# A selective-scan layer on one core: tiles of four states by 32 channels, with C's product shared by VectorE and GpSimd

## The chip, the cores and the metric

The kernel runs on one core of a Trainium2 chip. The metric is the device time of one execution in microseconds (us); less is better. In the text DVE is VectorE, ACT is ScalarE, POOL is GpSimd, PE is TensorE and SP is SyncE, which here only issues DMAs. All five run their own instruction streams and meet at semaphores.

## The reference

For 16 sequences of 512 tokens with 512 features, all in float32:

```python
xn = layernorm(x)                                  # no affine part
xz = einsum('bld,ed->bel', xn, W_in)               # 2 x 1024 channels
x, z = split(xz)
x = silu(causal_conv4(x) + conv_b)                 # depthwise, this is u
dt_r, B, C = split(x @ W_x.T, [32, 48])            # 32 + 16 + 16 columns
delta = softplus(dt_r @ W_dt.T + dt_bias)          # 1024 channels
for t in tokens:                                   # per channel d, state n
    state = state * exp(delta*A) + (delta*u) * B   # A = -exp(A_log)
    y[d] = sum_n state[d, n] * C[n]
y = (y + D*u) * silu(z)
s = (y @ H) @ W_out.T                              # H: 1024-point Hadamard
g = silu(sum_r xn @ factors[r] / sqrt(8) + bias)
out = x_in + s * g
```

The recurrence is 1024 channels x 16 states for each sequence: 128 rows of 128 partitions by 512 tokens, 2048 over the 16 sequences.

## The kernel before

**Tiles.** A tile of the recurrence is 128 channels of one state on the partitions, 512 tokens along the row. One sequence has 8 channel tiles x 16 states = 128 scans, done in 32 steps of four scans (`STEPS`, `HALF`): step s does state s // 2 and half s % 2 of the channel tiles. For each scan ACT writes `decay = exp(a * delta)` into one of three PSUM banks (L514), POOL writes `dbu = dtu * b_rep` for two scans at a time (L714, both operands in SBUF; `b_rep` is one row of B copied to all partitions by a DMA), and DVE does the scan (L810), with `h` in SBUF.

**C and the sum over states.** Token-major C is a per-partition scalar only when tokens lie on the partitions. So PE turns `h` by 128x128 transposes (L302, four for each of four token blocks of a step) into `ht`, and DVE multiplies by the C column and adds to `acc` (L829, or L823 for the first state), four instructions of 128x512 a step. The sum over states thus lies on DVE, and y has to be turned back at the end (L390).

**Side work.** All that is not the recurrence is laid beside it by tables of due times (`X_TILE`, `Z_TILE`, `FFN`, `OUT`, `AT`), in units of a step, which each engine's loop goes through in eighths (`ticks`, `sides`, `round_`). While sequence t is scanned, the next one's x tiles (PE L326, ACT L544 and L554, DVE taps L871), its x_dbl (PE L337) and delta (PE L359, ACT L582 to L603, POOL L728, DVE L889) are made, and the previous one's z tiles (PE L374, DVE L907), ffn (PE L403) and output (PE L418, DVE L952, POOL L754). The queue of each engine is in order. Rounds 2 to 13 are a hardware loop (`Fori`) and the rest is written out.

**Prologue and end.** Before the first scan the first sequence goes through all of its side work, and the weights are prepared: H is folded into W_out (PE L461, ACT L666, DVE butterflies L989) and the factors are added (DVE L976).

Of the kernel before, what the change touches and what calls it, by code (L numbers as in the profile page):

```python
# [7 lines left out]
F32 = mybir.dt.float32  # L8
ALU = mybir.AluOpType
# [3 lines left out]
P = 128  # L13
# [9 lines left out]
HALF = DT // 2  # L23
STEPS = 2 * NS
SCANS = HALF * STEPS
MACS = TT * STEPS
# [4 lines left out]
X_TILE = [1 + 2 * i for i in range(DT)]  # L31
X_PROJ = 17
DT_TILE = [20.125 + i for i in range(DT)]
NORM = [28 + i for i in range(TT)]
Z_TILE = [2 * i for i in range(DT)]
FFN = [15.75, 17.25, 18.5, 19.75]
OUT = [21.25, 23.25, 25.5, 27.5]
AHEAD = DT + TT
AHEAD_AT = X_TILE + [20.5 + 2.5 * j for j in range(TT)]


AT = {
    "x_tile": (0.375, 0.75, 1, 1),
    "tap": (1.75, 1.5, 1.875, 2),
    "x_tanh": 3,
    "x_plus": 3.25,
    "x_silu": 4,
    "x_proj": (0.5, 0.5, 0.5, 1, 1.5, 1.5, 2, 2),
    "take_xdbl": 3.25,
    "c_turn": 3,  # L50
    "take_c": 3.25,
    "dt_tile": 1,
    "relu": 2,
    "sp_exp": 2.5,
    "sp_ln": 2.75,
    "sp_add": 3,
    "dtu": 3,
    "stats": (-1.75, -1.5, -1.25),
    "rstd": -0.5,
    "shift": -0.625,  # L60
    "normalise": 0.5,
    "n_turn": 1,
    "xnt": 2,
    "z_tile": (0.75, 0.75, 1, 1.25),
    "z_tanh": 2,
    "z_silu": 1.875,
    "y_turn": 2.125,
    "scale_u": 1.5,
    "take_y": 3,
    "skip": 3.25,  # L70
    "gate": 4,
    "ffn": (0.5, 0.75, 1, 1.25),
    "f_tanh": 2,
    "f_silu": 1.375,
    "out": (0.25, 0.5, 0.75, 1, 1.25, 1.5, 1.75, 2),
    "out_gate": 2.5,
    "residual": 3.5,
}

LN_TABLE, TANH_TABLE = 22.375, 31  # L80
LAST = 36


class Count:
# [19 lines left out]
def ticks(last):  # L104

    return [tick / 8 for tick in range(8 * last)]


def program(nc, x, w_in, w_x, w_dt, w_out, a_log, conv_w, chan, factors, bias, consts,
            u_dram, xn_dram, b_dram, out):  # L110
    ctx = ExitStack()
    with ctx:
# [11 lines left out]

# [5 lines left out]
        a_sb = sb("a_sb", [P, DT * NS])  # L130
# [8 lines left out]
        delta = sb("delta", [P, 2, DT, TOK])  # L139
        dtu = sb("dtu", [P, 2, DT, TOK])  # L140
        acc = sb("acc", [P, DT, TT, P])
        acc_f = sb("acc_f", [P, DT, TT, P])
        h = [sb(f"h{i}", [P, HALF, TOK]) for i in range(2)]
        dbu = [sb(f"dbu{i}", [P, 2, TOK]) for i in range(2)]
        b_rep = [sb(f"b_rep{i}", [P, TOK]) for i in range(2)]
        c_now = sb("c_now", [P, TT, NS])
        c_next = sb("c_next", [P, TT, NS])
        xnt = sb("xnt", [P, KT, TOK])
        xnt_b = sb("xnt_b", [P, KT, TOK])

        x_in = [buf[:, :, :].rearrange("p a b -> p (a b)") for buf in w_xt + w_zt]
# [35 lines left out]
        n_xspill = count("n_xspill", 1, 16)  # L187

# [5 lines left out]
        n_plus = count("n_plus", DT)  # L194
# [57 lines left out]
        def turn(b):  # L252
            return b % 2
# [999 lines left out]
```

## Time and profile before

| | |
|---|---|
| median of 3 runs | 4522.36 us (4521.31 to 4522.86) |
| profiled execution | 4525.5 us, its span 4523.7 us |
| busy: DVE, PE, POOL, ACT | 4337.4, 3510.4, 3163.8, 2305.5 us |
| mean granted TensorE clock | 0.906 |
| DMA | 300.55 MB, mean 66 GB/s |

The span runs from the first to the last instruction. An engine's busy time is the time in which at least one of its instructions was executing, so the sum of the durations in a group can be longer. A float32 matmul stands in the trace as two records, a transpose as one. "[1.25 <-ACT decay]" behind an instruction is the time its engine sat idle before it, and what ended that.

### The profile page before, as it was taken

How to read it: one execution, taken by the hardware profiler on the slowest of the kernel's cores; microseconds unless marked ns; L12 is line 12 of the kernel's file. 1: busy time of each engine (PE TensorE's matmuls, PEld its weight loads, DVE VectorE, ACT ScalarE, POOL GpSimd, SP SyncE). 2: the span in 40 equal slices, each digit the busy share in tenths (PEclk: the TensorE clock that was granted, in tenths of full speed). 3: DMA queues.
4: the chain of work that ended last, by engine and by line, in shares of the span. 5: the costliest groups of instructions: out<-in, count | busy, mean ns of one | idle time of the engine just before them, and what ended most of it. 6: DMA issues, size and time to landing. Idle time of an engine off the chain costs nothing.

```text
span 4523.7 us, 59645 instructions
## 1 busy us (share of the span) xinstructions
PE 3510.4 (78%) x13264; PEld 1777.1 (39%) x13264; DVE 4337.4 (96%) x5201; ACT 2305.5 (51%) x3566; POOL 3163.8 (70%) x1652
## 2 busy tenths in 40 slices
PE   6677877878777787877878778787787878778787
PEld 2334343334334343343433334343343433434443
DVE  5999999999999999999999999999999999999996
ACT  4455555555555555455555555555555555555441
POOL 2666777677776777777777676777767777777773
PEclk8767989989898998989989899898989989899898
DMA  4102122121211212122121221212112121221211
GB/s 166 56 31 80 51 77 71 45 92 38 88 61 59 87 38 87 54 74 75 43 88 48 78 70 45 92 38 87 61 59 87 38 87 54 73 75 34 79 33 54
DMA packets 145997, 300.55 MB, mean 66 GB/s; under 512 B 16641, under 2 KB 17025, under 8 KB 140322
## 3 DMA queue, kind: packets, MB, share of 16 engines
q1 hardware_dynamic: 145570, 295.86, 19.8%
q8 instruction: 146, 2.39, 0.2%
q14 instruction: 281, 2.30, 0.2%
HBM read 228.16 MB, written 67.63 MB: 65 GB/s over the span
## 4 chain that ended last, share of the span: by engine, by line
DVE 58%; issue 28%; PE 10%; DVEq 2%; ACT 1%; DMA 1%; SPq 0%; POOL 0%; ACTq 0%; POOLq 0%
DVE h L810 26%; DVE acc L829 18%; DVE dtu L871 4%; DVE dtu L889 3%; PE pf L337 3%; PE ht L302 2%; DVEq L99 2%; DVE sz L907 2%; DVE acc L823 2%; PE px L403 1%; PE pb L418 1%; DVE stats L839 1%; DVE acc_f L829 1%; PE pb L374 1%; PE px L418 1%
## 5 line engine op out<-in xcount | busy, mean ns | idle before, releaser
L714 POOL TENSOR_TENSOR dbu<-dtu,b_rep 128x1024 f32<-128x1024 f32 x1024 | 2417.0, 2360 | 1216.3 <-DVE h L810 1208.9
L810 DVE TENSOR_TENSOR_SCAN h<-decay,dbu 128x512 f32<-128x512 f32 x2048 | 2471.8, 1207 | 16.6 <-ACT decay L514 16.5
L514 ACT ACTIVATE decay<-delta,a_sb 128x512 f32 (+1 forms) x2048 | 1415.6, 692 | 2020.2 <-DVE h L810 2010.4
L302 PE MATMUL ht<-ident,h 128*128 128x128 f32 x8192 | 1423.2, 303 | 898.6 <-DVE h L810 454.4
L302 PEld LDWEIGHTS ht<-ident,h 128*128 128x128 f32 x8192 | 1014.6, 153 | 2119.6 <-issue 1104.8
L829 DVE SCALAR_TENSOR_TENSOR acc<-ht,c_now,acc 128x512 f32<-128x512 f32 x1792 | 1301.5, 726 | 22.1 <-PE ht L302 20.6
L374 PE MATMUL pb<-xnt_b,w_zt 128*128 128x512 f32 x960 | 499.9, 624 | 11.1 <-ACT yb L629 7.6
L326 PE MATMUL pf<-xnt,w_xt 128*128 128x512 f32 x992 | 504.2, 612 | 4.9 <-DMA w_xt<-in_w_in 2.0
L418 PE MATMUL pb<-wc_sb,acc_f 128*128 128x512 f32 x512 | 302.0, 680 | 3.7 <-DVE acc_f L928 3.7
L418 PE MATMUL px<-wc_sb,acc_f 128*128 128x512 f32 x512 | 277.7, 630 | 0.0
L871 DVE SCALAR_TENSOR_TENSOR dtu<-pf,cw,dtu 128x511 f32 (+1 forms) x372 | 270.8, 728 | 1.9 <-ACT dtu L544 1.1
L403 PE MATMUL px<-f_sb,xnt_b 128*128 128x512 f32 x480 | 257.0, 618 | 1.0 <-DVE gf L936 1.0
L721 POOL TENSOR_TENSOR dtu<-dtu,sp 128x512 f32 (+1 forms) x128 | 167.5, 1309 | 58.1 <-ACT sp L560 58.1
L374 PEld LDWEIGHTS pb<-xnt_b,w_zt 128*128 128x128 f32 x960 | 161.5, 199 | 97.7 <-issue 94.9
L326 PEld LDWEIGHTS pf<-xnt,w_xt 128*128 128x128 f32 x992 | 162.6, 193 | 90.2 <-issue 82.2
L889 DVE TENSOR_TENSOR dtu<-dtu,delta (+1 forms) x128 | 169.7, 1326 | 16.0 <-POOL delta L728 16.0
L728 POOL TENSOR_TENSOR delta<-delta,sp 128x512 f32 (+1 forms) x128 | 162.0, 1266 | 20.2 <-ACT sp L596 20.2
L359 PE MATMUL pf<-xdbl,wdt_sb 32*128 32x512 f32 x248 | 157.0, 716 | 1.1 <-ACT sp L582 0.8
L739 POOL TENSOR_TENSOR yb<-yb,side 128x512 f32<-128x512 f32 x120 | 152.6, 1272 | 0.0
L746 POOL TENSOR_TENSOR acc_f<-yb,sz 128x512 f32<-128x512 f32 x120 | 152.4, 1270 | 0.0
L337 PE MATMUL pf<-dtu,wx_sb 128*64 (+1 forms) x256 | 147.9, 711 | 4.3 <-DVE dtu L871 4.0
L829 DVE SCALAR_TENSOR_TENSOR acc_f<-ht,c_now,acc 128x512 f32<-128x512 f32 x128 | 93.1, 728 | 23.8 <-PE ht L302 23.5
(96 smaller groups left out, 2342.1 us busy)
## 6 DMA issues: line engine op xcount, KB each, us to landing
b_rep<-b_dram SPq DMA_DIRECT2D x256, 256.0 KB, 3.3
w_xt<-in_w_in SPq DMA_DIRECT2D x136, 256.0 KB, 2.8
u_dram<-dtu SPq DMA_DIRECT2D x128, 256.0 KB, 2.0
side<-u_dram SPq DMA_DIRECT2D x128, 256.0 KB, 2.9
w_zt<-in_w_in SPq DMA_DIRECT2D x120, 256.0 KB, 3.1
xn_dram<-xnt SPq DMA_DIRECT2D x16, 1024.0 KB, 6.6
side<-in_x SPq DMA_DIRECT2D x64, 256.0 KB, 2.7
xnt_b<-xn_dram SPq DMA_DIRECT2D x15, 1024.0 KB, 5.7
```

Source lines behind the costliest of these rows:

```text
L302: mm = e.transpose(ht[j % 2][:, i, :], h[s % 2][:, i, j * P:(j + 1) * P], ident[:, :])
L326: mm = e.matmul(x_bank(b, i)[:, :], w_xt[i % 2][:, k, :], xnt[:, k, :], start=k == 0, stop=k == KT - 1)
L337: mm = e.matmul(pf[0:NX, :], wx_sb[:, i, :], dtu[:, turn(b), i, :], start=i == 0, stop=i == DT - 1)
L374: mm = e.matmul(pb[:, :], w_zt[i % 2][:, k, :], xnt_b[:, k, :], start=k == 0, stop=k == KT - 1)
L403: e.matmul(px[:, :], xnt_b[:, k, j * P:(j + 1) * P], f_sb[:, k, :], start=k == 0, stop=False)
L418: mm = e.matmul(back_bank[j % 2][:, :], g[:, j * P:(j + 1) * P], wc_sb[:, i, :], start=i == 0, stop=i == DT - 1)
L514: e.activation(decay[q % 3][:, :], delta[:, turn(b), tile, :], ACT.Exp, bias=0.0, scale=a_sb[:, n:n + 1]).then_inc(n_decay.sem, 1)
L714: e.tensor_tensor(dbu[q % 2][:, :, :], dtu[:, turn(b), tile:tile + 2, :], b_rep[n % 2][:, None, :].broadcast_to([P, 2, TOK]), ALU.mult).th ...
L810: e.tensor_tensor_scan(h[s % 2][:, i, :], decay[q % 3][:, :], dbu[q // 2 % 2][:, i % 2, :], 0.0, ALU.mult, ALU.add).then_inc(n_scan.sem, 1)
L829: op = e.scalar_tensor_tensor(out=to[:, tiles, j, :], in0=ht[j % 2][:, :, :], scalar=c, in1=acc[:, tiles, j, :], op0=ALU.mult, op1=ALU.add)
L871: e.scalar_tensor_tensor(out=v, in0=x_bank(b, i)[:, 0:TOK - k], scalar=w, in1=v, op0=ALU.mult, op1=ALU.add).then_inc(n_tap.sem, 1)
L889: e.tensor_tensor(dtu[:, turn(b), i, :], dtu[:, turn(b), i, :], delta[:, turn(b), i, :], ALU.mult).then_inc(n_dtu.sem, 1)
```

## The change

The recurrence gets another tile: 4 states (`NN`) x 32 channels (`CH`) on the partitions. A step is now one group of four states of a 128-channel tile, with four scans (`RR`, one for each 32 channels), and 32 steps again make a sequence. Eight periods of four steps (16 scans, `SLOTS`) make a round; period k scans channel tile k.

B and C are both needed as rows over tokens, each repeated over 32 partitions (`b_rep`, `c_rep`, four groups each, loaded once a sequence); delta and delta*u are needed repeated over the four states. They go to DRAM and come back by eight DMAs a period (`load_reps`). C is multiplied ahead of the sum: scans 0 and 2 of a step go to a PSUM bank `hp` and DVE multiplies them into `hc`; scans 1 and 3 go straight to `hc` in SBUF and POOL multiplies both in place with one instruction, which stands between the two input products of a step. PE sums over the states with a 0/1 matrix `sel` (`state_sum`), four matmuls with 32 output columns each, into `yp`, where D*u has been put by a matmul with a diagonal (`skip`). The transposes of h, the accumulation on DVE and the turn of y are gone. The due-time tables are replaced by a fixed place in the period: `sides(t, k, u)` behind scan u on DVE, `sides(t, k, a)` behind decay a on ACT, `period(t, k)` on PE and SP. The last addition of softplus (L728), the product of silu (L721) and the gate (L746) move from POOL to DVE, the addition of D*u (L739) from POOL to PE, the switch between ACT's function tables is made once for each delta tile (it was once for each sequence), and the hardware loop covers rounds 1 to 13.

```diff
-HALF = DT // 2
-STEPS = 2 * NS
-SCANS = HALF * STEPS
+NN, CH = 4, 32
+RR = P // CH
+GG = NS // NN
+STEPS = DT * GG
+SCANS = STEPS * RR
+SLOTS = GG * RR
...
+            # PE
+            def state_sum(b, s):
+                n_cmd.wait_ge(e, b, 2 * (s + 1))
+                n_cmp.wait_ge(e, b, s + 1)
+                for r in range(RR):
+                    mm = e.matmul(yp[r * CH:(r + 1) * CH, :], sel[:, :], hc[:, s % 2, r, :],
+                                  start=False, stop=True, tile_position=(0, r * CH), skip_group_check=True)
+                mm.then_inc(n_ysum.sem, 1)
+            def period(t, k):
+                if 1 <= k <= TT and known(t - 1):
+                    out_mm(t - 1, k - 1, range(KT, DT))
+                if known(db):
+                    if k == 6:
+                        x_proj(db)
+                    else:
+                        dt_mm(db, di)
+                if known(xb):
+                    x_mm(xb, xi, (0, 1))
+                if k > 0:
+                    state_sum(t, GG * k - 1)
...
+                x_mm(xb, xi, (2, 3))
+                skip(t, k)
+                state_sum(t, GG * k)
+                z_mm(t, k, (0, 1))
...
+                z_mm(t, k, (2,))
+                if k == 6 and known(db):
+                    dt_mm(db, di)
+                z_mm(t, k, (3,))
...
+                state_sum(t, GG * k + 1)
+                state_sum(t, GG * k + 2)
+                if k >= TT:
+                    ffn(t, k - TT)
+                elif known(t - 1):
+                    out_mm(t - 1, k, range(KT))
...
+            # ACT, sides(t, k, a)
+                if known(db) and k != 6:
+                    if a == 3:
+                        abs_relu(db, di)
+                    if a == 4:
+                        sp_exp(db, di)
+                        e.preload_act_table_set("natural_log_exp_and_others")
+                    if a == 5:
+                        sp_ln(db, di)
+                    if a == 6:
+                        e.preload_act_table_set("exp_and_others")
+                    if a == 9:
+                        take_delta(db, di)
+                if a == 7 and known(xb):
+                    tap0(xb, xi)
...
+            # POOL
+            def inputs(b, s, p):
+                i, g, m = s // GG, s % GG, 2 * s + p
...
+                n_scan.wait_ge(e, b, 2 * m - 6)
+                e.tensor_tensor(dbu[:, m % 4, :, :], dtu_rep[:, i % 2, 2 * p:2 * p + 2, :],
+                                b_rep[:, g:g + 1, :].broadcast_to([P, 2, TOK]), ALU.mult).then_inc(n_dbu.sem, 1)
+            def weigh(b, s):
...
+                n_scan.wait_ge(e, b, RR * (s + 1))
+                e.tensor_tensor(hc[:, s % 2, 1::2, :], hc[:, s % 2, 1::2, :],
+                                c_rep[:, g:g + 1, :].broadcast_to([P, 2, TOK]), ALU.mult).then_inc(n_cmp.sem, 1)
+            def round_(t):
+                for s in range(STEPS):
+                    k, g = divmod(s, GG)
+                    for p in range(2):
+                        inputs(t, s + 1, p)
...
+                        if p == 0:
+                            weigh(t, s - 1)
+                    if 1 <= k <= TT:
+                        if g == 1 and known(t - 1):
+                            residual(t - 1, k - 1)
+                        if g == 3 and known(t + 2):
+                            rstd(t + 2, k - 1)
...
+            # DVE
+            def scan(b, q):
+                s, r = divmod(q, RR)
+                n_decay.wait_ge(e, b, q + 1)
+                if r % 2 == 0:
+                    n_dbu.wait_ge(e, b, q // 2 + 1)
+                    n_cmd.wait_ge(e, b, q // 2)
+                if r == 1:
+                    n_ysum.wait_ge(e, b, s - 1)
+                to = hc[:, s % 2, r, :] if r % 2 else hp[:, :]
+                e.tensor_tensor_scan(to, decay[q % 3][:, :], dbu[:, q // 2 % 4, r % 2, :],
+                                     0.0, ALU.mult, ALU.add).then_inc(n_scan.sem, 1)
+            def weigh(b, s, r):
...
+                e.tensor_tensor(hc[:, s % 2, r, :], hp[:, :], c_rep[:, g, :], ALU.mult).then_inc(n_cmd.sem, 1)
+            # DVE, sides(t, k, u): bn 1, aggr 9, eps 11, shift 14 (k 1 to 4); silu_f or gate_out 3; gate_y(k-1) 4;
+            #   sp_add 6, times_delta 8 (13 and 14 at k == 6); taps 7, 9, 11; silu_z 12; u_tile 15
+            def round_(t):
+                for k in range(DT):
+                    for u in range(SLOTS):
+                        q = SLOTS * k + u
+                        scan(t, q)
+                        if u % 2:
+                            weigh(t, q // RR, q % RR - 1)
+                        sides(t, k, u)
...
+            # SP
+            def load_reps(b, i):
+                n_dspill.wait_ge(e, b, i + 1)
+                n_decay.wait_ge(e, b, SLOTS * (i - 1))
+                for r in range(RR):
+                    src = delta_dram[b, i, r * CH:(r + 1) * CH, :].unsqueeze(0).broadcast_to([NN, CH, TOK])
+                    e.dma_start(delta_rep[:, i % 2, r, :], src).then_inc(n_drep[i % 2].sem, 16)
```

(The lines that begin with a hash are captions put in for the reader.) On DVE, `gate_y` waits for the last `state_sum` of the tile before; `skip` waits for `gate_y`, since both use `yp`. In the prologue the x tiles of sequence 0 use two banks, with `x_mm(0, i)` and `tap0(0, i)` waiting for `u_tile(0, i - 2)`; then come four layer-norm rows of sequence 1, two delta tiles, the 24 butterflies, and `load_reps(0, 0)`, which SP issues after the butterflies because the fold uses its buffers. All eight factor loads stand ahead of w_xt tiles 2 and on in SP's queue, and POOL adds the factors.

## Rows read from the trace of the kernel before

**Rows 1.** The page: span, and busy time of each engine.
```profile
span 4523.7 us, 59645 instructions
PE 3510.4 (78%) x13264; PEld 1777.1 (39%) x13264; DVE 4337.4 (96%) x5201; ACT 2305.5 (51%) x3566; POOL 3163.8 (70%) x1652
```
**Rows 2.** Windows: prologue, scans, end; length, then busy by engine, clock, DMA share.
```profile
0.00:123.00 123.00, 74.06 (x148) 28.65 (x148) 64.77 (x98) 57.66 (x91) 33.79 (x30) 0.84 0.45 157
123.00:4468.00 4345.00, 3395.37 (x13005) 1727.43 (x13005) 4254.82 (x5079) 2247.84 (x3477) 3124.93 (x1618) 0.91 0.20 64
4468.00:4523.70 55.70, 40.93 (x112) 20.98 (x112) 17.85 (x25) 0.00 (x0) 5.06 (x4) 0.80 0.21 66
```
**Rows 3.** Timeline of DVE, late in the loop: start, duration, line, operation.
```profile
4434.72 1.22 DVE L810 TENSOR_TENSOR_SCAN h<-decay,dbu 128x512 f32<-128x512 f32 x1
4435.85 0.67 DVE L961 SCALAR_TENSOR_TENSOR dtu<-sp,pf 128x512 f32<-128x512 f32 x1
4436.43 0.75 DVE L829 SCALAR_TENSOR_TENSOR acc<-ht,c_now,acc 128x512 f32<-128x512 f32 x1
4437.09 0.68 DVE L952 TENSOR_TENSOR sz<-pb,gf 128x512 f32<-128x512 f32 x1
4437.69 1.22 DVE L810 TENSOR_TENSOR_SCAN h<-decay,dbu 128x512 f32<-128x512 f32 x1
```
**Rows 4.** Groups by line, shapes kept apart: busy, mean ns, idle before.
```profile
L810 DVE TENSOR_TENSOR_SCAN h<-decay,dbu 128x512 f32<-128x512 f32 x2048 | 2471.8, 1207 | 16.6 <-ACT decay L514 16.5
L714 POOL TENSOR_TENSOR dbu<-dtu,b_rep 128x1024 f32<-128x1024 f32 x1024 | 2417.0, 2360 | 1216.3 <-DVE h L810 1208.9 <-issue 6.6 <-DVE dtu L889 0.3
L889 DVE TENSOR_TENSOR dtu<-dtu,delta x96 | 132.1, 1376 | 0.0
L754 POOL TENSOR_TENSOR sz<-sz,side 128x512 f32<-128x512 f32 x32 | 53.3, 1665 | 41.6 <-DVE sz L952 41.6
L601 ACT ACT_TABLE_LOAD x16 | 20.5, 1283 | 0.3
```
**Rows 5.** Timeline of DVE in the prologue.
```profile
38.91 2.45 DVE L871 SCALAR_TENSOR_TENSOR dtu<-pf,cw,dtu 128x511 f32<-128x511 f32 x3
41.28 5.97 DVE L989 TENSOR_TENSOR acc_f<-acc 128x512 f32<-128x512 f32 x8
98.54 0.69 DVE L889 TENSOR_TENSOR dtu<-dtu,delta 128x512 f32<-128x512 f32 x1 [6.46 <-POOL delta L728]
```
**Rows 6.** Timeline of POOL in the loop, instructions behind one another.
```profile
2002.62 2.36 POOL L714 TENSOR_TENSOR dbu<-dtu,b_rep 128x1024 f32<-128x1024 f32 x1 [3.11 <-DVE h L810]
2004.93 1.27 POOL L728 TENSOR_TENSOR delta<-delta,sp 128x512 f32 x1
2006.15 0.55 POOL L767 TENSOR_TENSOR rs<-mv,power 128x1 f32<-128x1 f32 x1
2006.67 2.36 POOL L714 TENSOR_TENSOR dbu<-dtu,b_rep 128x1024 f32<-128x1024 f32 x1
```
**Rows 7.** Timeline of PE: 16 records are eight float32 matmuls.
```profile
49.71 6.71 PE L326 MATMUL px<-xnt,w_xt 128*128 128x512 f32 x8 [4.58 <-DVE dtu L871]
81.91 8.78 PE L337 MATMUL pf<-dtu,wx_sb 128*64 128x512 f32 x16 [3.99 <-DVE dtu L871]
4498.33 7.03 PE L418 MATMUL px<-wc_sb,acc_f 128*128 128x512 f32 x16
4505.20 7.03 PE L418 MATMUL pb<-wc_sb,acc_f 128*128 128x512 f32 x16
```
**Rows 8.** Group of PE's weight loads for L337, 64 columns wide.
```profile
L337 PEld LDWEIGHTS pf<-dtu,wx_sb 128*64 128x64 f32 x256 | 35.8, 161 | 73.1 <-issue 68.3 <-DVE dtu L871 4.8
```
**Rows 9.** Timeline of DVE at the head of a round of the hardware loop.
```profile
2024.02 1.22 DVE L810 TENSOR_TENSOR_SCAN h<-decay,dbu 128x512 f32<-128x512 f32 x1 [1.25 <-ACT decay L514]
2026.82 0.75 DVE L829 SCALAR_TENSOR_TENSOR acc_f<-ht,c_now,acc 128x512 f32<-128x512 f32 x1 [1.57 <-PE ht L302]
```
**Rows 10.** Waits of DVE in the scans: us in total, times, longest.
```profile
DVE gf L936 <- ACT gf L636: 32.6, 14, 2.4
```
**Rows 11.** Page, DMA queue: packets, MB, share of 16 engines' span; one issue.
```profile
q1 hardware_dynamic: 145570, 295.86, 19.8%
side<-u_dram SPq DMA_DIRECT2D x128, 256.0 KB, 2.9
```

More of the change, by code:

```diff
@@ new lines, in x_mm, with x_proj @@
+            def x_mm(b, i, ks):
+                for k in ks:
+                    if k == 0:
+                        n_xnt.wait_ge(e, b, TT)
+                        n_u.wait_ge(e, b, i - first(b))
+                        n_wx[i % 2].wait_ge(e, b, i // 2 + 1)
+                    mm = e.matmul(x_bank(b, i)[:, :], w_xt[i % 2][:, k, :], xnt[:, k, :], start=k == 0, stop=k == KT - 1)
+                    if k == KT - 1:
+                        mm.then_inc(n_in.sem, 1)
+            def x_proj(b):
+                n_dtu.wait_ge(e, b, 0)
+                n_dcopy.wait_ge(e, b, 0)
+                n_xnt.wait_ge(e, b + 1, TT) if known(b + 1) and not first(b) else None
+                for i in range(DT):
+                    n_u.wait_ge(e, b, i + 1)
+                    mm = e.matmul(px[0:NX, :], wx_sb[:, i, :], u_sb[:, i, :], start=i == 0, stop=i == DT - 1)
+                mm.then_inc(n_xproj.sem, 1)
@@ L452, in _ @@
             p_load.wait_ge(e, 0, LOADS)
-            for now in ticks(LAST):
-                norm(now, 0)
+            for j in range(TT):
+                x_turn(0, j)
             p_wout.wait_ge(e, 0, 2)
             for i in range(DT):
-                bank = (decay + [pb])[i % 4][:, :]
                 if i >= 4:
                     p_hcopy.wait_ge(e, 0, i - 3)
-                e.matmul(bank, ident_had, acc[:, i, :, :].rearrange("p a b -> p (a b)"),
-                         start=True, stop=True).then_inc(p_h.sem, 1)
@@ L495, in _ @@
+            for i in range(DT):
+                x_mm(0, i, range(KT))
+            x_proj(0)
+            dt_mm(0, 0)
+            dt_mm(0, 1)
+            n_dtu.wait_ge(e, 0, 2)
+            n_dcopy.wait_ge(e, 0, 2)
+            for j in range(TT):
+                x_turn(1, j)
+            x_mm(1, 0, range(KT))
+            x_mm(1, 1, range(KT))
+            p_act.wait_ge(e, 0, 4 + DT)
             p_fold.wait_ge(e, 0, 24)
             p_fscale.wait_ge(e, 0, 1)
+            def round_(t):
+                for k in range(DT):
+                    period(t, k)
@@ L973, in add_factor @@
+            p_dve.wait_ge(e, 0, 1)
+            for j in range(TT):
+                rstd(0, j)
+            for r in range(1, FACTORS):
                 p_f[0].wait_ge(e, 0, 1)
@@ L1019, in round_ @@
[L1019 to L1033 removed]
+            e.memset(ones, 1.0)
@@ L1212 @@
+            for j in range(TT):
+                store(BATCH - 1, j)
+            n_store.wait_ge(e, BATCH - 1, TT)
 def kernel(**inputs):
```

1472 lines of the change are left out of this document (597 added, 875 removed).

## The prediction, made before the changed kernel was run

> **What bounds the kernel now.** I read the page first, then windows by stage, then DVE's timeline, then the other engines where the change leans on them. The page has DVE busy 96% of the span, with PE at 78% and POOL at 70% [rows 1]. The windows split it: 123 us before the first scan, 4345 us of scans with DVE busy in 4254.8, 55.7 us behind the last one [rows 2]. So the kernel costs what DVE's instructions cost from start to start. The timeline gives these pitches: a scan 1.13 us (4434.72 to 4435.85), an accumulation from `ht` 0.66, a two-input product with one input in PSUM 0.60 (L952) or 0.58 (L961) [rows 3]. Scans never wait for long: 16.6 us over 2048 [rows 4]. The 2048 accumulations are 2048 x 0.65 = 1330 us of DVE, and they are what the new tile replaces.
>
> **DVE, term by term.** All counts are for the 16 sequences.
> - Scans: still 2048 x 1.13 = 2314. Half of them now write PSUM, which no row shows on DVE; the two kinds of product in [rows 3] differ by 0.08, so I bound this by 0.08 either way, 1024 x 0.08 = 80 us, and take 0.
> - C's product on DVE: two a step, 1024. Nearest row L952 (PSUM times SBUF into SBUF), 0.60: 614. Bounds: 0.58 below, and above 0.74, the pitch of a product that reads two SBUF tensors (5.97 us for eight) [rows 5]; that is -20 to +143 us.
> - Side work, the tiles outside prologue and end: taps 3 x 118 x 0.66 = 234; `u_tile` 118 x 0.58 = 68; `sp_add` and `times_delta` 2 x 126 x 0.60 = 151; `silu_z` 128 x 0.58 = 74; `gate_y` 128 x 0.60 = 77; `silu_f` 64 x 0.58 = 37; `gate_out` 60 x 0.60 = 36; the four layer-norm instructions 0.9 x 56 = 50. Sum 727. None of these reads two SBUF tensors; that matters, since L889, which does, takes 1376 ns beside a busy POOL [rows 4] and 0.69 us with POOL idle [rows 5].
> - A new wait: scan q (even) waits for DVE's own product just in front of it. Three taps that wait for one another take 2.45 us, a pitch of 0.855 against 0.66 [rows 3, 5], so 0.2 each time nothing stands between: u = 5, 13 and half of the u = 1, 2.5 a period, 128 x 0.5 = 64.
>
> Sum 2314 + 614 + 727 + 64 = 3719 us, or 232.4 a sequence (before: 4345 / 16 = 271.6).
>
> **POOL.** Each step has three products of 128x1024 at a pitch of 2.31 (2002.62 to 2004.93) [rows 6]: 6.93 us, 3548 in all, with 60 residuals at 1.22 and 56 `rstd` at 0.52 about 3650. This is 2% under DVE. The order inputs, weigh, inputs leaves room: the first input product of step s + 1 may start two scans before step s - 1 ends and is needed a whole step later, and the weighing starts when step s - 1 ends and gives its result 2.4 us later, while DVE needs the bank of `hc` back only in the second scan of step s + 1, some 8 us on. So I cost POOL at nothing, under cover of DVE; without the cover it is the rival below.
>
> **PE.** Eight float32 matmuls of 512 columns follow at 6.87 us, 0.86 each (4498.33 to 4505.20) [rows 7]. The 8192 transposes go. In their place come 128 sums of four matmuls a sequence. A sum costs between one matmul, if the four strips run beside one another, 0.86, and four, 3.43. The row for narrow outputs speaks for the upper end: eight matmuls with 64 columns took 8.78 us, no less than wide ones [rows 7]; but those all use one strip of the output, one behind the other, and here the four are independent. I take 0.86 plus four weight loads of 0.16 [rows 8], 1.5 us. Then PE has 140 x 0.86 + 32 x 1.5 = 168 us a sequence and does not bound by its amount. It does by its order. `gate_y`, behind scan 4 of a period, waits for the last sum of the tile before. From the weighing of step 4k - 2, PE has: a sum, half an output tile (3.43), the other half (3.43), `dt_mm` 0.86, two x matmuls 1.72, the sum: 12.4 us at full clock, 13.7 at the granted 0.91 [rows 2]. DVE takes, for the same stretch, 7.2 + 7.0 + 1.13 - 2.4 = 12.9 (step 3 and step 0 of a period by the pitches above, one scan, less POOL's 2.4). So DVE waits 0.8 us in periods 1 to 4. In period 6 the path is a sum, an ffn tile 4.3, `x_proj` 6.9, 1.72, the sum: 15.9, at the clock 17.5, against 12.3: 5.2 us. In periods 1 to 4 also ACT is late: `abs_relu` waits for `dt_mm` until about 5 us into the period and two table loads of 1.28 [rows 4] follow among the decays; about 0.5 each. Together 3.2 + 5.2 + 2 = 10 us a sequence, 150 us.
>
> On the chip's rule for narrow matmuls: the Trainium skill (TensorE: Matmul & The Clock Gate, Part 3: Packing small matmuls) says matmuls placed in different column strips run concurrently, and gives 2.38x for three; by that a sum would be about 1.2 us. No run of before shows it, and its one row for narrow outputs, a single strip, shows no gain.
>
> **Loop heads.** The scans of before idle 90 us in all [rows 2], part of it at round heads, 1.25 + 1.57 in one of them [rows 9]; 32.6 us of it is the wait for `gf` [rows 10], whose tanh now comes long after its matmul. I keep 90 - 33 = 57.
>
> **Prologue.** Up to the last fold matmul as before, about 34 us. Then `x_mm(i)` waits for `u_tile(i-2)`, which stands behind the taps of i - 1, so matmuls, `tap0`, taps and `u_tile` follow one another: 3.4 to 6.7 (at 2.4 and 1.2 GHz) [rows 7] + 0.8 + 2.5 + 0.7, about 9.5 a tile. Tile 2's weights also stand behind 8 MB of factors, until about 58. So 58 + 6 x 9.5 = 115; four serial layer-norm rows 8; two delta tiles 14; butterflies 24 x 0.74 = 18 [rows 5]; reps, first inputs and the two x tiles of sequence 1 about 12: first scan at 167 (bounds 150 and 185) against 123.
>
> **End.** POOL's product 2.4, a sum 1.5, `gate_y` 0.7, 32 matmuls 27.5, gate, residual and store about 4.5, semaphores 1: 38 against 55.7.
>
> **DMA.** Each sequence moves about 37.5 MB, 600 MB in all. At [rows 11] 295.86 MB took 19.8% of the span, so this is 40% of it. A period's eight copies (2 MB, some 6 us at that rate, and 2.9 to land) have over 20 us. Hidden; if not, the first decay of each period is late.
>
> **Sum.** 167 + 3719 + 57 + 150 + 38 = 4131 us span. The profiled execution of before is 1.8 above its span and 3.1 above the median, so about 4130.
>
> **Rivals.**
> - *DVE alone bounds.* PE's path has its 0.8 us to spare after all (a sum nearer 0.86, a higher clock). For it: POOL and ACT have room. Against: `x_proj` alone is 6.9 us. Without the 150: 3980.
> - *Each sum also costs a change of mode.* The last record of a run of matmuls ends 0.16 behind the next start's pitch (7.03 against 6.87) [rows 7]; paid on the way into and out of each sum, two sums in the path, 0.7 us more in five periods, 55 us: 4185. The Trainium skill (TensorEngine Tiling (Array Packing), Key Properties) has the rule behind it, that a change of tiling mode drains the engine; no run here shows it yet.
> - *POOL bounds.* The residual, 128x512 as the addition of 1.27 us in [rows 6], takes 1665 ns [rows 4], so POOL is slowed in some company. If the weighing is by the same 1.31, a step is 7.65, 3917 + 103 in all: with the other terms about 4285. Against: the 1024 input products all lie at 2.36.
> - *The strips run one after another, with PE at full clock.* A sum is 3.43 and the path 3.9 longer: waits of 3.4 in periods 1 to 4, 7.5 in 6, 1.4 in 0, 5 and 7, 25 us a sequence: 4390.
> - *The other side: the same at the clock of now.* At 0.91 those waits are 5.1 x 4 + 9.4 + 2.8 x 3 = 38 us a sequence and the total 4590, slower than before. It decides where the waits pass (4522 - 3981) / 16 = 34 us a sequence, at `gate_y`. For it: the 64-column row, and 230 us of matmul a sequence in 271. Against: a busier PE has been granted more.
>
> **How the numbers follow.** Forecast 4130 (own range 4040 to 4230) 52%; DVE alone 12%; mode changes 12%; POOL 8%; serial 9%; serial and slow 7%. The range 3980 to 4400 takes in all but the last and some 6% of the tails. What can be told from no change here is about 0.2%, 9 us; faster 92%, same 1%, slower 7%.
>
> **What would show it.** Right: product pitch 0.60 and scans 1.13 whichever bank they write; records of the four sums overlapping; all products of POOL at 2.36; DVE's idle in its waits for PE at `gate_y`, above all in period 6; first scan near 167. Wrong: scans beyond 1.25 us; products over 0.7; sums at 3.4; DVE waiting for POOL's `dbu`, or for decays behind the table loads, by more than 100 us.

## The result: slower by 13%, and the profile after

The changed kernel takes 5117.4 us (median of four, 5114.8 to 5119.4) against 4522.6: ratio 1.131, 95% interval 1.129 to 1.133. 4130 was predicted, range 3980 to 4400. The profiled execution has a span of 5113.0.

The page of the changed kernel: span, busy times, the DMA queue (packets, MB, share of 16 engines' span), and the chain that ended last, by engine.
```profile
span 5113.0 us, 50961 instructions
PE 2963.4 (58%) x8848; PEld 977.9 (19%) x8848; DVE 3746.7 (73%) x4506; ACT 2402.3 (47%) x3558; POOL 3707.0 (73%) x1675
...
q1 hardware_dynamic: 307394, 612.04, 35.7%
...
DMA 26%; SPq 19%; issue 15%; PE 14%; DVE 12%; POOL 10%; ACT 3%; DVEq 0%; POOLq 0%; ACTq 0%
```
DVE's instructions became cheaper as forecast, 4337 to 3747 us [rows 1]. But DVE was busy 96% of the span before and is now busy 73%, as is POOL. No compute engine bounds the kernel; DMA and its issuing sequencer lead the chain, 45% together. The queue carries 612 MB, where 600 were forecast, and is only 36% busy, where 40% were ([rows 11] for before).

Windows of the changed kernel, the three stages of [rows 2] (length, busy by engine, granted clock, DMA share, GB/s):
```profile
0.00:168.60 168.60, 83.85 (x150) 34.19 (x150) 55.61 (x102) 48.15 (x76) 38.60 (x21) 0.75 0.36 135
168.60:5074.00 4905.40, 2846.04 (x8618) 929.92 (x8619) 3687.02 (x4398) 2353.59 (x3481) 3662.46 (x1651) 0.77 0.36 121
5074.00:5113.00 39.00, 33.47 (x81) 13.80 (x79) 4.05 (x6) 0.60 (x1) 5.92 (x5) 0.98 0.07 27
```
Prologue and end are near the forecast (167 and 38). The scans take 4905 us where 3719 + 57 + 150 = 3926 were forecast: 38.3 us for each of 128 periods, not 30.7.

The waits of the changed kernel (total us, times, longest):
```profile
POOL dbu L587 <- DMA dtu_rep<-dtu_dram: 788.8, 78, 54.0
...
DVE hc L668 <- DMA c_rep<-bc_dram: 381.0, 32, 21.0
DVE rs L685 <- POOL rs L601: 362.6, 64, 8.6
...
DVE hp L660 <- ACT decay L421: 191.0, 78, 9.3
POOL dbu L587 <- DMA b_rep<-bc_dram: 174.8, 15, 12.2
```
POOL waits for the repeated `dtu`. DVE waits mostly for `c_rep` and, oddly, for the tiny `rs` (the scale of the layer norm, made by `rstd` on POOL). The timeline of one period tells why (start, duration, engine, line, operation, and in brackets idle time and its releaser):
```profile
2402.88 2.87 SPq L900 DMA_DIRECT2D delta_rep<-delta_dram  x4
...
2406.08 10.11 SPq L905 DMA_DIRECT2D dtu_rep<-dtu_dram  x4
...
2428.89 1.23 DVE L660 TENSOR_TENSOR_SCAN hp<-decay,dbu 128x512 f32<-128x512 f32 x1
2429.33 2.34 POOL L587 TENSOR_TENSOR dbu<-dtu_rep,b_rep 128x1024 f32<-128x1024 f32 x1 [8.06 <-DMA dtu_rep<-dtu_dram]
...
2431.63 2.34 POOL L595 TENSOR_TENSOR hc<-hc,c_rep 128x1024 f32<-128x1024 f32 x1
...
2433.93 2.35 POOL L587 TENSOR_TENSOR dbu<-dtu_rep,b_rep 128x1024 f32<-128x1024 f32 x1
2436.24 0.55 POOL L601 TENSOR_TENSOR rs<-mv,power 128x1 f32<-128x1 f32 x1
2436.82 0.21 DVE L685 TENSOR_SCALAR rs<-mv,rs 128x1 f32<-128x1 f32 x1 [6.70 <-POOL rs L601]
2436.95 1.22 DVE L660 TENSOR_TENSOR_SCAN hc<-decay,dbu 128x512 f32<-128x512 f32 x1
...
2438.66 0.68 DVE L702 SCALAR_TENSOR_TENSOR u_sb<-pf,xs 128x512 f32<-128x512 f32 x1
...
2439.58 0.33 SPq L862 DMA_DIRECT2D u_dram<-u_sb  x1
...
2440.23 0.59 SPq L900 DMA_DIRECT2D delta_rep<-delta_dram  x1
```
The eight copies are issued from 2402.88 on, and POOL's first product from them starts at 2429.33, about 26 us later. Behind it, in POOL's order, stand the product with C, the second input and `rstd`: 7.5 us. DVE's row `rs` waits for the last of these and holds up the scans and `u_tile` behind it. The spill of `u` waits for `u_tile`, and the next eight copies stand behind that spill on SP. So it is a loop: 26.4 + 7.5 + 3.4, in all 37.4 us from 2402.88 to 2440.23.

`rstd` runs only in periods 1 to 4 of a round, so this loop is there alone. The times from one issue of `delta_rep` copies to the next in this round are 37.4, 38.0, 37.3 and 37.6 us for periods 1 to 4, then 28.7, 41.9, 45.1 and 44.5 for periods 5, 6, 7 and 0. Timeline of SP, three of these issues:
```profile
2553.21 2.86 SPq L900 DMA_DIRECT2D delta_rep<-delta_dram  x4
...
2581.90 2.84 SPq L900 DMA_DIRECT2D delta_rep<-delta_dram  x4
...
2623.84 2.85 SPq L900 DMA_DIRECT2D delta_rep<-delta_dram  x4
```
In period 5 POOL waits 8.6 us for `dtu_rep` too, but `rstd` does not run there, and DVE waits for nothing. The price of this wait comes in period 6:
```profile
2581.53 2.34 POOL L595 TENSOR_TENSOR hc<-hc,c_rep 128x1024 f32<-128x1024 f32 x1
2583.92 1.93 PE L333 MATMUL yp<-hc,sel 128*32 128x512 f32 x8 [8.58 <-POOL hc L595]
2585.78 1.12 PE L286 MATMUL px<-ident,x_in 128*128 128x128 f32 x4
...
2587.02 0.59 ACT L434 COPY xnt<-px 128x512 f32<-128x512 f32 x1 [9.25 <-PE px L286]
...
2588.39 1.23 DVE L660 TENSOR_TENSOR_SCAN hp<-decay,dbu 128x512 f32<-128x512 f32 x1 [7.30 <-ACT decay L421]
```
The late product with C makes PE's sum late, the matmuls behind it are late, ACT's copy waits for one of them with the decays behind it, and DVE waits 7.3 us for a decay. In period 7 POOL waits 12.0 us for `b_rep` and DVE 4.1 for `c_rep`, in period 0 DVE waits 20.5 us for `c_rep`.

Windows of 3 us in and beside that period (columns as above):
```profile
2403.00:2406.00 3.00, 3.00 (x8) 1.19 (x7) 3.00 (x5) 0.46 (x1) 3.00 (x2) 1.00 0.26 97
...
2421.00:2424.00 3.00, 0.00 (x0) 0.00 (x0) 3.00 (x6) 1.53 (x3) 0.27 (x1) 0.50 1.03 274
...
2427.00:2430.00 3.00, 0.00 (x0) 0.00 (x0) 2.90 (x4) 0.99 (x2) 0.67 (x1) 0.50 0.26 96
```
While only the copies run, the DMA share stands at 0.26: 4 of 16 engines, at some 97 GB/s. When other transfers join, the same queue shows 1.03 and 274 GB/s. So it is not DRAM, or the size of the rows, that holds the copies: each uses four engines. Its source has an outermost dimension of 4 (`unsqueeze(0).broadcast_to([NN, ...])`), the repeat over the states. The Trainium skill has a rule on this (DMA: Bandwidth & Descriptors, Why a DMA increments its semaphore by 16 and not by 1; again in Rules for kernel authors): the number of engines is the largest up to 16 that divides the slowest dimension of both access patterns, so that a leading zero-stride repeat confines the transfer. By that rule: four engines, as the row shows.

### The profile page after: what moved, and what is told of

Its sections match the earlier page's. It is cut to its first block, busy times and chain, and to the rows that moved or that the text cites. A ratio compares the mean times of both kernels' runs of the same rounds, so it can differ in the third digit from the quotient of the medians.

```text
span 5113.0 us, 50961 instructions
## 1 busy us (share of the span) xinstructions
PE 2963.4 (58%) x8848; PEld 977.9 (19%) x8848; DVE 3746.7 (73%) x4506; ACT 2402.3 (47%) x3558; POOL 3707.0 (73%) x1675
## 2 busy tenths in 40 slices
DMA packets 307754, 615.15 MB, mean 120 GB/s; under 512 B 22433, under 2 KB 22817, under 8 KB 304066
## 3 DMA queue, kind: packets, MB, share of 16 engines
q1 hardware_dynamic: 307394, 612.04, 35.7%
## 4 chain that ended last, share of the span: by engine, by line
DMA 26%; SPq 19%; issue 15%; PE 14%; DVE 12%; POOL 10%; ACT 3%; DVEq 0%; POOLq 0%; ACTq 0%
DMA dtu_rep<-dtu_dram 16%; SPq L905 13%; POOL hc L595 5%; DMA c_rep<-bc_dram 5%; SPq L900 5%; DMA b_rep<-bc_dram 4%; POOL dbu L587 4%; DVE hp L660 4%; PE pb L308 3%; DVE hc L660 3%; DVE hc L668 3%; PE yp L333 2%; PE pb L319 2%; PE px L268 2%; ACT decay L421 2%
## 5 line engine op out<-in xcount | busy, mean ns | idle before, releaser
L587 POOL TENSOR_TENSOR dbu<-dtu_rep,b_rep 128x1024 f32<-128x1024 f32 x1024 | 2401.6, 2357 | 1141.7 <-DMA dtu_rep<-dtu_dram 788.8
L421 ACT ACTIVATE decay<-delta_rep,a_sb 128x512 f32<-128x512 f32 x2048 | 1396.4, 688 | 1725.6 <-DVE hp L660 988.4
L333 PE MATMUL yp<-hc,sel 128*32 128x512 f32 x4096 | 669.0, 731 | 1903.2 <-POOL hc L595 1902.1
L660 DVE TENSOR_TENSOR_SCAN hp<-decay,dbu 128x512 f32<-128x512 f32 x1024 | 1253.7, 1224 | 297.5 <-ACT decay L421 191.0
L595 POOL TENSOR_TENSOR hc<-hc,c_rep 128x1024 f32<-128x1024 f32 x512 | 1203.9, 2351 | 155.2 <-DVE hc L660 151.5
L660 DVE TENSOR_TENSOR_SCAN hc<-decay,dbu 128x512 f32<-128x512 f32 x1024 | 1233.4, 1204 | 92.8 <-PE yp L333 48.3
L668 DVE TENSOR_TENSOR hc<-hp,c_rep 128x512 f32<-128x512 f32 x1024 | 680.1, 664 | 381.2 <-DMA c_rep<-bc_dram 381.0
L319 PE MATMUL pb<-wc_sb,g_all 128*128 128x512 f32 x960 | 502.5, 683 | 0.0
L308 PE MATMUL pb<-f_sb,xnt_b 128*128 128x512 f32 x512 | 318.6, 778 | 0.0
L693 DVE SCALAR_TENSOR_TENSOR xs<-pf,cw,xs 128x511 f32<-128x511 f32 x372 | 272.8, 733 | 51.6 <-ACT xs L441 50.4
L275 PE MATMUL px<-xdbl,wdt_sb 32*128 32x512 f32 x256 | 148.1, 659 | 10.8 <-DVE dts L713 10.1
## 6 DMA issues: line engine op xcount, KB each, us to landing
w_xt<-in_w_in SPq DMA_DIRECT2D x128, 256.0 KB, 12.3
w_zt<-in_w_in SPq DMA_DIRECT2D x128, 256.0 KB, 10.2
```

Source lines behind the costliest of these rows:

```text
L308: e.matmul(pb[:, :], xnt_b[:, k, j * P:(j + 1) * P], f_sb[:, k, :], start=k == 0, stop=False)
L319: mm = e.matmul(o_bank(b, j)[:, :], g_all[:, i, j * P:(j + 1) * P], wc_sb[:, i, :], start=i == 0, stop=i == DT - 1)
L333: mm = e.matmul(yp[r * CH:(r + 1) * CH, :], sel[:, :], hc[:, s % 2, r, :], start=False, stop=True, tile_position=(0, r * CH), skip_group_c ...
L421: e.activation(decay[q % 3][:, :], delta_rep[:, i % 2, r, :], ACT.Exp, bias=0.0, scale=a_sb[:, n:n + 1]).then_inc(n_decay.sem, 1)
L587: e.tensor_tensor(dbu[:, m % 4, :, :], dtu_rep[:, i % 2, 2 * p:2 * p + 2, :], b_rep[:, g:g + 1, :].broadcast_to([P, 2, TOK]), ALU.mult).th ...
L595: e.tensor_tensor(hc[:, s % 2, 1::2, :], hc[:, s % 2, 1::2, :], c_rep[:, g:g + 1, :].broadcast_to([P, 2, TOK]), ALU.mult).then_inc(n_cmp.s ...
```

## The experiments

The theory: the copies are slow because of the outermost 4, and the in-order queues (POOL, DVE, SP) close a loop around them. Rivals: POOL's order alone; POOL as the bound at 73% busy; copies of B and C; the waits for PE from the prediction. The kernel before was timed with each group: 4524.5 (twice) and 4524.6. The diffs leave out the semaphore increments and the guards for the first and last round.

**1. The copies of delta and delta*u over all engines.** Same bytes and same eight DMAs a period, but each fills the 32 partitions of one state with all four channel groups, so that 32 is outermost.
```diff
-for r in range(RR):
-    src = delta_dram[b, i, r * CH:(r + 1) * CH, :].unsqueeze(0).broadcast_to([NN, CH, TOK])
-    e.dma_start(delta_rep[:, i % 2, r, :], src)
+for n in range(NN):
+    src = delta_dram[b, i].rearrange("(r c) t -> c r t", c=CH)
+    e.dma_start(delta_rep[n * CH:(n + 1) * CH, i % 2, :, :], src)
```
(The same for `dtu`.)

> The changed kernel with delta and delta*u replicated by four DMAs as before, but cut by state (32 partitions x 4 channel blocks, 32 rows outermost) instead of by channel block (4 states outermost, each repeated). Same bytes, same number of DMAs, same waits. Theory A (a copy whose outermost dimension is 4 runs on 4 of the 16 DMA engines: the share of the DMA engines was 0.26 at 95 GB/s while only these ran): the eight copies take about 8 us instead of 22 to 26, POOL no longer waits for dtu_rep (788.8 us before), and since B's and C's copies keep the old form and their waits (381 us on DVE, 175 on POOL) the time falls to 4350 to 4650. Theory B (the volume, twice that of the kernel before, is what the queue can't carry): unchanged, 5050 to 5150.

Measured: 4200.8 us (4193.4 to 4202.2), ratio 0.928 (0.926 to 0.929): 917 us less, and past the low end of what was expected. POOL's wait for `dtu_rep` fell from 789 to 78 us. The miss has a cause: the wait for `c_rep` fell as well, 381 to 97, though B and C's copies were as before. They had stood behind the slow copies in SP's order.

**2. B and C's copies too.** Each becomes four DMAs of 32 partitions.
```diff
-src = bc_dram[b, g * NN:(g + 1) * NN, :].unsqueeze(1).broadcast_to([NN, CH, TOK])
-e.dma_start(b_rep[:, g, :], src)
+for n in range(NN):
+    src = bc_dram[b, g * NN + n:g * NN + n + 1, :].broadcast_to([CH, TOK])
+    e.dma_start(b_rep[n * CH:(n + 1) * CH, g, :], src)
```


> As e1, and B's and C's copies too are spread: four DMAs of 32 partitions for each group of four states instead of one with 4 outermost. Theory A: waits for c_rep, b_rep and dtu_rep all but vanish, and what the prediction priced is left: 4050 to 4250. Theory B: 5050 to 5150. Theory C (POOL is the bound once DMA is not: 3707 us busy of three products a step): POOL busy above 90%, and the time 4250 to 4400.

Measured: 4110.1 us (4108.3 to 4112.1), ratio 0.908 (0.907 to 0.910), 91 us below the first and inside the 4050 to 4250 expected. Here the copies are in time, as the prediction took them to be. Its page:
```profile
span 4110.3 us, 51644 instructions
PE 2936.0 (71%) x8848; PEld 969.5 (24%) x8848; DVE 3732.2 (91%) x4506; ACT 2409.9 (59%) x3558; POOL 3711.2 (90%) x1675
...
q1 hardware_dynamic: 327362, 612.12, 57.5%
```
Windows of it, all scans and the time of one period's copies:
```profile
156.00:4072.00 3916.00, 2818.54 (x8618) 921.59 (x8619) 3672.39 (x4399) 2362.37 (x3483) 3665.37 (x1651) 0.84 0.59 151
...
2403.00:2406.00 3.00, 3.00 (x8) 1.01 (x7) 3.00 (x5) 0.00 (x0) 3.00 (x3) 1.00 1.08 224
```
Timeline of it, the issues of those copies:
```profile
2400.73 1.82 SPq L902 DMA_DIRECT2D delta_rep<-delta_dram  x4
...
2402.87 1.74 SPq L907 DMA_DIRECT2D dtu_rep<-dtu_dram  x4
```
The bytes are the same, 612 MB; the share beside a period's copies is 1.08 at 224 GB/s, not 0.26 at 97; issuing the `dtu` copies takes 1.74 us, not 10.11. The rate is 2.3 times, not four times, the narrow one: by these windows an engine moves some 24 GB/s when 4 work and 14 when all 16 do. Why it is slower then stays open. The packets of the same bytes take 57.5% of 4110 us of the queue, where they took 35.7% of 5113. The scans take 3916 us, where 3926 were forecast.

The number of packets also tells how many engines worked. Packets under 512 B rise from 22433 to 34721 with experiment 1 and to 42401 with this one: by 12288 = 1024 x (16 - 4), and by another 7680 = 512 x 16 - 128 x 4. That is one small packet for each engine of each copy, with 4 engines for a narrow copy and 16 for a wide one.

**3. B and C alone.** The edit of experiment 2 without that of 1.

> The changed kernel with only B's and C's copies spread, those of delta and delta*u as they are. Theory A: the period of about 37 us, set by the eight narrow copies, stays in seven periods of eight; the waits at the head of a sequence shrink: 4750 to 4950. Theory B: 5050 to 5150.

Measured: 5085.1 us, ratio 1.124: 32 us less, where 4750 to 4950 was expected, a clear miss. `c_rep` is still waited for 285 us and `dtu_rep` 784. With experiment 1 this says that the large copies are the main cause, and the B and C copies matter mostly once those are out of the way (91 us).

**4. Order alone, copies narrow.** POOL's product with C ahead of both inputs.
```diff
+weigh(t, s - 1)
 for p in range(2):
     inputs(t, s + 1, p)
-    if p == 0:
-        weigh(t, s - 1)
```


> The changed kernel with POOL's product with C placed ahead of both input products of a step. Theory A: the copies still set the period, the time moves by less than 60 us either way. Theory D (the loss comes from where the product stands in POOL's queue, behind an input product that waits for its copy): DVE's and PE's waits for POOL shrink by several hundred us and the time falls below 4800.

Measured: 4838.5 us, ratio 1.069, 279 us less with the same slow copies. I had expected under 60; the rival had it below 4800. The late copy stops what stands behind the first input. Taking one item out of its way shortens the loop somewhat and frees period 6 (table below). DVE still waits 330 us for `rs`.

**5. Product with C and `rstd` both ahead of the inputs, copies narrow.** As 4, with `rstd` moved up as well.

> The changed kernel with its narrow copies, but on POOL both the product with C and rstd ahead of the input products of their step, so that neither stands behind an input product that waits for its copy. Theory A as a loop (copies 26 us, then input products, rstd, shift, u_tile, and only then the next copies): the loop is cut in periods 1 to 4, a period is bounded by the 29 us of DVE or the 26 us of copies, and what is left over e2 are the waits for B's and C's copies at the head of a sequence, some 430 us: 4450 to 4650. If the narrow copies bound by their throughput alone: as e4, 4840, within 1%.

Measured: 4609.8 us, ratio 1.019, as expected. The wait for `rs` is down to the 5 us of experiment 2, and the loop is gone; together the order is worth 508 us. Most of what is left over experiment 2 is the wait for `c_rep`, 435 us in 32 waits.

Mean time from one issue of `delta_rep` copies to the next, by SP's timeline over rounds 1 to 13, in us:

| periods | changed kernel | copies wide (2) | order of 4 | order of 5 |
|---|---|---|---|---|
| 1 to 4 together | 151.0 | 124.3 | 143.0 | 125.6 |
| 5 | 29.0 | 28.7 | 28.7 | 28.5 |
| 6 | 42.3 | 31.7 | 31.9 | 33.6 |
| 7 | 44.7 | 32.6 | 41.4 | 41.4 |
| 0 | 44.4 | 28.5 | 48.4 | 48.4 |
| a round | 311.4 | 245.8 | 293.5 | 277.5 |

The loop of periods 1 to 4 is 27 of the 66 us that a round loses, and the order alone takes nearly all of it away. Period 6 is 11, and periods 7 and 0, where B's and C's copies for the next sequence stand behind the large ones, are 28; there the order gives nothing in sum. So the slow copies made the loss, and queues in which unrelated work stands behind their consumer made about half of it.

**6. The rule pushed the other way.** Each of the eight copies is cut in two, with an outermost dimension of 2; everything else as in the changed kernel (one run).
```diff
-    src = delta_dram[b, i, r * CH:(r + 1) * CH, :].unsqueeze(0).broadcast_to([NN, CH, TOK])
-    e.dma_start(delta_rep[:, i % 2, r, :], src)
+    for m in range(2):
+        src = delta_dram[b, i, r * CH:(r + 1) * CH, :].unsqueeze(0).broadcast_to([2, CH, TOK])
+        e.dma_start(delta_rep[m * 64:(m + 1) * 64, i % 2, r, :], src)
```


> The changed kernel with each copy of delta and delta*u cut in two, the outermost dimension 2 instead of 4; same bytes, twice the DMAs. Theory A (as many DMA engines as the outermost dimension): share of the DMA engines 0.13 and some 48 GB/s while only these run, the eight copies' worth takes 44 to 52 us, a period 55 us and more: 6300 to 7400. If the width of 4 came from the repeated source or from the rows of 2 KB: as the changed kernel, 5000 to 5250.

Measured: 7687.1 us, somewhat above the 6300 to 7400 expected. Window of this kernel in the middle of a period's copies:
```profile
3120.00:3123.00 3.00, 0.00 (x0) 0.00 (x0) 3.00 (x4) 1.41 (x3) 0.00 (x0) 0.50 0.13 49
```
Two of 16 engines, half the rate. With an outermost 2, 4 and 32 the share is 0.13, 0.26 and full. A theory of short rows or of DRAM's limit would not give the halving with the outermost dimension. The packets under 512 B are 22433 again, as twice the copies on half the engines should give.

**7 and 8. Where C's product stands, copies wide.** Experiment 2 with the product ahead of both inputs (7), and behind both (8).

> e2 (all copies spread) with POOL's product with C ahead of both input products of a step. Theory A (the place of this product matters only because the input product behind which it stands waits for its copy): with the copies in time it makes no difference, within 0.3% of e2, 4095 to 4125. Theory D (the place matters by itself): off by 1% or more.

> e2 (all copies spread) with POOL's product with C behind both input products of a step. Weigh first cost 62 us over e2. If what counts is how little POOL idles for the scans, last is as good as between or better: 4080 to 4115. If what counts is how soon the product is there for the sum (PE's path to gate_y, one product of 2.3 us later here), last is slower than e2: 4130 to 4200.

Measured: ahead 4171.8 (4166.0 to 4175.7), 62 us above experiment 2, and not equal as expected; behind 4394.1 (4381.8 to 4404.0), 284 above, and outside both ranges given (4080 to 4115 and 4130 to 4200). Ahead, POOL reaches the product before DVE's last scan of the step and stands idle: 304 us, against 197 between, and DVE's wait for `rs` grows from 5 to 96 us. Behind, the sums are late and so is all that PE has after them: ACT's wait for `dt_mm` grows from 234 to 396 us, and DVE's waits for decays from 73 + 37 to 186 + 52, for `gate_y` from 44 to 87 and for an output tile (`ob`) from 0 to 69. The timeline of that kernel, start of a period:
```profile
2411.34 0.69 DVE L740 TENSOR_TENSOR ob<-pb,gf 128x512 f32<-128x512 f32 x1 [1.26 <-PE pb L319]
...
2412.49 2.36 POOL L595 TENSOR_TENSOR hc<-hc,c_rep 128x1024 f32<-128x1024 f32 x1
2412.53 0.69 ACT L457 ACTIVATE sp<-px,ch 128x512 f32<-128x512 f32 x1 [6.75 <-PE px L275]
...
2414.11 1.06 PE L333 MATMUL yp<-hc,sel 128*32 128x512 f32 x8
2414.56 1.23 DVE L659 TENSOR_TENSOR_SCAN hp<-decay,dbu 128x512 f32<-128x512 f32 x1 [2.54 <-ACT decay L421]
```
So the place between the inputs is the best of the three, once the copies are wide.

**9. PE's order, copies wide.** `dt_mm` ahead of the half output tile, and in period 6 the last sum ahead of `x_proj` and of the two x matmuls that follow it.
```diff
+if known(db) and k != 6:
+    dt_mm(db, di)
 out_mm(t - 1, k - 1, range(KT, DT))
-if k == 6: x_proj(db)
-else: dt_mm(db, di)
 state_sum(t, GG * k - 1)
+if known(db) and k == 6:
+    x_proj(db)
```


> e2 with PE's order changed at the head of a period: dt_mm ahead of the half output tile (periods 1 to 4) and in period 6 the last sum of the tile before ahead of x_proj. The prediction priced dt_mm's place at 2 us a sequence and gate_y's wait in period 6 at 5; e2 shows 110 us of waits for decays in all and 43.5 us at gate_y. Expected: gate_y's wait gone, decays' wait halved, 4000 to 4060. Rival (POOL, busy 90% in e2, takes over at once): 4090 to 4110.

Measured: 4097.5 us (4093.2 to 4100.1), ratio 0.905 (0.904 to 0.907), the fastest that computes everything. It is 12.6 us below experiment 2, as the rival had it, and not 50 to 110. DVE's waits for decays fell as meant, from 73 + 37 to 13 + 5 us; others rose: in the scans, `xs` from 3 to 44, `gate_y` of tiles 0 to 2 from nothing to 34, of the others it fell from 44 to 13, and `ob` rose from 0 to 19. So the waits moved from one place to another, and their sum in the scans without `c_rep` fell only from 159 to 138.

**10. Less POOL.** Experiment 9 with POOL's product on one of its two blocks; C's product on the fourth scan of each step is left out.
```diff
-e.tensor_tensor(hc[:, s % 2, 1::2, :], ..., c_rep[...].broadcast_to([P, 2, TOK]), ALU.mult)
+e.tensor_tensor(hc[:, s % 2, 1:2, :], ..., c_rep[...], ALU.mult)
```


> e10 with POOL's product with C on one of its two blocks only, so the fourth scan of each step goes to the sum unweighted; POOL does 512 x 1.1 = 560 us less, all other engines do the same. If POOL, busy 91% in e10, holds DVE up: the time falls by more than 60 us, to 3960 to 4040. If DVE alone bounds, as the prediction's sum has it: within 25 us of e10, 4075 to 4110.

Measured: 3978.8 us (3975.3 to 3993.9), ratio 0.881 (0.879 to 0.883), 119 below experiment 9. The group of POOL's product with C in this kernel (busy, mean ns; idle before, by releaser):
```profile
L596 POOL TENSOR_TENSOR hc<-hc,c_rep 128x512 f32<-128x512 f32 x512 | 651.4, 1272 | 479.0 <-DVE hc L661 478.8
```
The time is in the range given for POOL as a hindrance (3960 to 4040). POOL now waits 479 us for the scans, where with two blocks it waits 187. Half the product takes 1.27 us, so 1.1 us a step is saved, some 550 in all, and 119 of it reach the time. DVE waits for POOL's `dbu` in neither kernel's scans. What fell are its waits for PE and ACT there, from 138 to 35 us: `xs` 44 to 8, `gate_y` 34 + 13 to 2 + 2, `ob` 19 to none, the sum ahead of a scan into `hc` 9 to none, decays 19 to 24. This fits POOL's time reaching DVE by way of PE, whose sum waits for POOL's product. Part may be that POOL comes to the product sooner and part that the product itself is 1.1 us shorter; the run doesn't part these.

## Why the prediction was wrong

**The step that failed is the DMA term.** It took the copies' duration from their volume and the rate of all engines, "2 MB, some 6 us at that rate", and called them hidden, with "over 20 us" of room. Measured: 26 us from the first issue to POOL's first product, at 0.26 of the engines and 97 GB/s. Even on all engines the rate beside them is 224 GB/s, by which 2.1 MB take an estimated 9 us. [Rows 11] was the wrong row for it: the transfer in it has 128 partitions outermost, while the copies' access pattern, which can be read in the code, has 4. A share of "40%" of the engines' time says nothing of one transfer that can use four. The range was too narrow for the same reason: no bound was set for a DMA of a shape that the trace of before didn't show, and no rival had the copies late. The one rival that was slower than before, 4590 with 7%, had another cause, strips one after another at a low clock, which no run showed. That term cost 5117.4 - 4110.1 = 1007 us, 917 of them with the eight copies of a period and 91 more with B and C's.

**The place named for a late copy was wrong too.** "The first decay of each period is late" names `delta_rep`. No wait of ACT for `delta_rep` is among the waits of the changed kernel. Of DVE's waits for decays, 191 + 44 us, the longest are in period 6 (7.3 us in the round shown), where ACT is late behind PE and POOL. The price starts at POOL's first input from `dtu_rep`, and behind it. The prediction counted what stands behind a waiting instruction on PE, but not on POOL and SP. Experiments 4 and 5 put 508 us on that.

**With the copies wide, the sum comes near: 4110 measured, 4130 forecast, in part by luck.** Term by term, from experiment 2, timeline of DVE late in the loop:
```profile
4057.59 1.20 DVE L660 TENSOR_TENSOR_SCAN hc<-decay,dbu 128x512 f32<-128x512 f32 x1
4058.71 0.67 DVE L668 TENSOR_TENSOR hc<-hp,c_rep 128x512 f32<-128x512 f32 x1
4059.51 1.23 DVE L660 TENSOR_TENSOR_SCAN hp<-decay,dbu 128x512 f32<-128x512 f32 x1
4060.64 1.20 DVE L660 TENSOR_TENSOR_SCAN hc<-decay,dbu 128x512 f32<-128x512 f32 x1
...
4066.75 0.67 DVE L717 SCALAR_TENSOR_TENSOR sz<-sz,pb 128x512 f32<-128x512 f32 x1
4067.34 1.21 DVE L660 TENSOR_TENSOR_SCAN hc<-decay,dbu 128x512 f32<-128x512 f32 x1
```
- Scans: 1.13 us into PSUM (4059.51 to 4060.64), 1.12 into SBUF (4057.59 to 4058.71). Taken: 1.13, right.
- A scan behind the product that it waits for starts 0.80 us after it (4058.71 to 4059.51); other products of two inputs have a pitch of 0.59 (4066.75 to 4067.34). The 0.2 of the new self-wait is right.
- Sum of four strips: 1.06 us for all four at full clock (in the fence of experiments 7 and 8), where one float32 matmul of 512 columns took 0.86 [rows 7]. They overlap; 1.5 was taken, 0.4 too much. ("128 sums of four matmuls a sequence" in the prediction is a slip: it is 32 sums, 128 matmuls, and its term uses 32.) The rivals with serial strips fall. The idle time of the weight loads is 0.76 us ahead of a sum and 0.84 behind it, 0.76 between two ordinary groups of matmuls beside it, and a sum at full clock takes 0.99 us from its start to the next matmul's (2408.73 to 2409.72 in the changed kernel). So the 0.7 us a pass of the rival with the changes of mode is not there, and it falls too.
- Prologue: 156 in experiment 2, 169 with slow copies, 167 forecast. The tiles took 10.2 us each, not 9.5, but the factors did not delay them. End: 38.3 and 38.
- PE: the sum is right by luck. At `gate_y` DVE waits only in period 6, 2.9 us (43.5 in 15), where 5.2 there and 0.8 in periods 1 to 4 were taken, some 134 us in all. The decays cost 110 us, where 4 x 0.5 x 16 = 32 were taken. Together 154 us, against 150. Of the two reasons given for the decays, `abs_relu` waiting for `dt_mm` is the main one: experiment 9 moves `dt_mm` and leaves the table loads, and 19 us remain. The granted clock in the scans was 0.84, not the 0.91 of [rows 2] that the term used.
- Loop heads: 57 was taken; the only other wait of DVE in the scans above 3 us is for `c_rep`, 45, which the prediction did not have.
- POOL "at nothing": its products are at 2.35, as forecast, and in experiment 2 its `dbu` never holds DVE, but it is not free. Experiment 10 puts up to 119 us on its product with C, and experiments 7 and 8 show 62 and 284 for a place only one product away. In experiment 2 this can only be within the 154 us of waits for PE and ACT, since PE's sum waits for POOL's product; the PE term had POOL's 2.4 us in its path and named only PE as the cause.
- "DVE alone", 3980, is the time of experiment 10 (3979), with a part of POOL's work left out.

**The signs named.** Waits for decays passed the 100 us given as a sign against the forecast (191 + 44, and 110 even with wide copies), though the prediction had them behind the table loads. POOL's `dbu`, the other sign, was at 67; DVE's largest waits, for `c_rep` and `rs`, were on no list.

## What to carry to other kernels

Before a DMA is costed by its bytes, read the slowest dimension of both its sides: a repeat written as the outermost dimension of 4 held it to 4 of 16 engines and 97 GB/s, where 224 were seen on all, and turning the same bytes so that the 32 partitions are outermost gained 917 us. Then ask what stands, in program order, behind the instruction that waits for it, on each queue up to the next issue of the same copy: if that comes full circle, the latency is the period. A queue that is 36% busy on average can be the bound; the share in a window of 3 us showed it at once.

## What the runs showed of the hardware

- A DMA's share of the engines went with its outermost dimension: 2 gave 0.13 (49 GB/s), 4 gave 0.26 (97 GB/s), 32 filled the queue (1.08 and 224 GB/s, with what else ran). So twice the engines gave twice the rate from 2 to 4, and four times the engines 2.3 times the rate from 4 to 16, in these windows.
- Slow transfers hold up others of the queue: with the narrow copies, `w_xt` landed after 12.3 us, with the wide ones after 4.5; a `dtu` issue of four took SP 10.1 us, and then 1.7.
- POOL's 128x1024 product takes 2.35 us at 90% busy, with DVE at 91% and the DMA share at 0.59, as it did in the quieter kernel before (2.36, [rows 4]).
- Four float32 matmuls in four column strips take 1.06 us together at full clock, against 0.86 for one. The Trainium skill (TensorE: Matmul & The Clock Gate, Part 3: Packing small matmuls) says that matmuls in different strips run concurrently; the trace agrees, with 4 x 0.86 / 1.06 = 3.2 times.
- Open: whether experiment 10's 119 us come from POOL reaching the product sooner or from the shorter product, and why experiment 3 gained only 32 us (its periods 1 to 7 are as in the changed kernel, and period 0 is 41.5 us, not 44.4), for which the large copies ahead on the same engines and in SP's order are an argument from experiment 1 and not a run of its own.
